# A routed decoder layer on one core: the routing's normalisation on ScalarE and its TensorE steps later in a batch, the expert block's loads in order of use, its table of tiles on 40 partitions

## The chip, the cores and the metric

The kernel runs on one core of a Trainium2 chip. What counts is the device time in microseconds of one execution. An engine is named as in the profile: PE is TensorE (PEld its weight loads), DVE is VectorE, ACT is ScalarE, POOL is GpSimd, SP is SyncE, which here only starts transfers.

## The reference, cut to what matters

One decoder layer, 16 batches of 100 tokens of width 128, float32. The cross attention has 16 heads and 1444 context rows per batch; the feed-forward part is a mixture of 16 experts of which each token takes two, plus a shared expert that every token passes through.

```python
x = x + attn(layernorm(x), WQ, WK, WV)                       # banded self-attention
x = x + xattn(layernorm(x), ctx, ctx, mask, ...)             # 16 heads, 1444 rows of context
x = x + ffn(layernorm(x), ...)

def ffn(x, ...):                                             # xf: 1600 x 128
    logits = xf @ Wg                                         # 16 experts
    _, topi = top_k(logits, 2)
    gates = softmax(where(mask_of(topi), logits, -inf))
    for e in range(16):
        h = silu(xf @ W1[e] + b1[e]) * (xf @ W11[e] + b11[e])
        y = y + (h @ W2[e] + b2[e]) * gates[:, e, None]
    z = silu(xf @ Ws1 + bs1) * (xf @ Ws11 + bs11) @ Ws2 + bs2
    return y + z
```

## The kernel before

The self-attention takes about the first 130 us, the cross attention lasts until about 1320 us, and the block of the experts is the rest.

**Cross attention.** A batch has 1600 rows (100 queries by 16 heads), cut into 12 row tiles of 128 and a 13th of 64 (`probs_half`). For each tile TensorE forms the scores in two halves (L1624); VectorE adds POOL's mask bias and takes the row's extreme (L1521, one instruction a half, and the second hands out `nmax`); ScalarE takes the exponentials (L1465); VectorE the reciprocal of the row sums (L1586); POOL multiplies (L1417, L1419). Then come the steps: pairs of row tiles make six groups, and a group has 6 or (the last group, with the half tile) 12 steps. A step transposes on TensorE (L1642), ScalarE writes the upper half of the split value (`pT_hi`, L1474) and VectorE the lower one (`pT_lo`, L1533), and three steps later TensorE multiplies by the context (L1674, L1670). A lowering of a step has the number of its step below: "step 28" is the 29th of 42.

Each engine runs a written list. `tensor_order` (L105) sorts TensorE's items by a fraction `at` of a batch; n is an item's place in that list, ORDER. `act_order`, `dve_order` and `pool_order` sort their own items by n plus an offset in places, so an offset of 2.2 means "after what belongs to the two next items of TensorE". `sync_order` does the same for SP's transfers. Waits are on counting semaphores, and each engine is in order: an instruction that waits holds all that follows it.

**The routing of batch b-1 runs within batch b**, for the 15 batches up to the last; the routing of the last one stands at the start of the expert block. TensorE projects the attention's result (0.41 of the batch); VectorE adds it to the rows (`route.rows`), takes the statistics (L429 to L435); POOL takes the root (`route_rstd`, L382); VectorE normalises (L439). TensorE transposes the rows ("turn", L407), VectorE copies them (L445), SP stores them; TensorE forms the logits (L413), VectorE copies them (L448) and finds the two largest (largest L451, places L454, floats L457, pick L461, choose L465, differ L467). ScalarE takes one exponential ("gate", L402), VectorE makes the two gate weights (total L470, inverse L473, second L476, less L479, expert L482). TensorE counts ranks (L419, L420), VectorE makes the addresses (ranks L485, rank L489, address L492, count L495), and POOL sends the rows to their experts' regions with two indirect transfers ("send", L388 to L396). Turn, logits and ranks share their PSUM banks with the projections of q and the context (`misc_bank`), which ScalarE and VectorE (L1567) empty. `ROUTE_LATE` holds the offsets of VectorE's routing steps.

**The expert block.** ScalarE starts some of its loads on its own queue, SP the weights. VectorE splits weights and tokens into upper and lower parts. Sixteen units of the shared expert follow (L2229 to L2242 on TensorE, Silu L2018 on ScalarE, L2130 and L2137 on VectorE); in each, one expert's weights are split (L1996, L1997, L2064, L2067). With unit 4 VectorE builds the tables (L2093 to L2115): which expert owns each of 40 tiles, and where each tile starts. The tables are computed on 128 partitions with the 640 pairs of tile and expert along each row. Then the loop of 40 gathered tiles (L2155 to L2189 on VectorE): every fourth slot VectorE splits four tiles of x (L2155), computes their owners, ids and gates ("meta", L2161 to L2166, six small instructions), and then lowers the hidden tile (L2183) that TensorE's second matmul (L2290) reads. POOL scatters the results (L1966), and a last pass adds them.

## Time and profile before

| | us |
|---|---|
| median of 3 runs | 1489.99 (1489.0 to 1493.08) |
| profiled execution | 1488.46 |
| its span | 1486.7 |
| busy TensorE / VectorE / ScalarE / POOL, share of the span | 94% / 75% / 59% / 61% |
| mean granted clock of TensorE | 0.981 |

The span runs from the first to the last instruction of the profiled execution. A row of a window below begins with the stretch and its length in us, then the busy time of each engine with its count of instructions, TensorE's granted clock (1.00 is 2.4 GHz), the DMA engines' busy share and GB/s. A row of time begins with its start and its length in us; the arrow `out<-in` names the tiles; what stands in brackets at its end is how long the engine stood idle before it and what ended that.

### The profile page before, as it was taken

Reading aid. Unit: us, or ns where it says so; the run is one execution under the profiler, and the core shown is the slowest. Engines: PE = TensorE matmul, PEld = TensorE weight load, DVE = VectorE, ACT = ScalarE, POOL = GpSimd, SP = SyncE. Lnnn points to the kernel's source line nnn. Section 1 sums busy time; section 2 is a strip of 40 time slices with the busy share of each in tenths; the row PEclk is TensorE's granted clock in tenths of the full one; section 3 lists DMA queues with packets and bytes.
Section 4 is the critical chain, followed back from the end, with each engine's and each line's share of the span. In section 5 each row is a group of like instructions: output and inputs, shape, how many; then the busy total and the mean of one; then the engine's idle time right before and its main releaser. Section 6 shows DMA issues by size and latency. Waiting matters only on the chain. (4 is left out here: it accounts for less than half of the span.)

```text
span 1486.7 us, 29684 instructions
## 1 busy us (share of the span) xinstructions
PE 1398.3 (94%) x10217; PEld 1341.1 (90%) x10217; DVE 1114.5 (75%) x2887; ACT 875.3 (59%) x1643; POOL 904.2 (61%) x970
## 2 busy tenths in 40 slices
PE   7789999999999999999999999999999999967785
PEld 5689999999999999999999999999999999956674
DVE  6667787878787777777777877787878786759565
ACT  5556565656565665565565656565656565646453
POOL 2566566666666666666666666666666676534353
PEclk9899999999999999999999999999999999988998
DMA  4334251423233242414141413131313121035212
GB/s 125 83 104 126 74 150 45 127 62 113 70 87 103 66 130 63 126 50 135 50 126 53 134 46 119 49 117 50 117 50 114 40 79 37 20 98 169 78 55 90
DMA packets 164810, 131.20 MB, mean 88 GB/s; under 512 B 79189, under 2 KB 158822, under 8 KB 164150
## 3 DMA queue, kind: packets, MB, share of 16 engines
q1 hardware_dynamic: 160228, 122.78, 29.3%
q0 software_dynamic: 3360, 5.47, 1.2%
q8 instruction: 83, 1.36, 0.4%
q10 hardware_dynamic: 1074, 1.05, 0.2%
q14 instruction: 65, 0.53, 0.1%
HBM read 96.08 MB, written 38.34 MB: 90 GB/s over the span
## 5 line engine op out<-in xcount | busy, mean ns | idle before, releaser
L1474 ACT CAST pT_hi<-banks 128x512 fp32r<-128x512 f32 (+1 forms) x672 | 358.5, 538 | 411.4 <-PE banks L1642 400.8
L1533 DVE TENSOR_TENSOR pT_lo<-banks,pT_hi 128x512 fp32r<-128x512 f32 (+1 forms) x576 | 356.4, 625 | 226.6 <-ACT pT_hi L1474 222.4
L1417 POOL TENSOR_SCALAR probs<-probs,row_inv 128x1408 f32<-128x1408 f32 x192 | 278.0, 1448 | 244.7 <-DVE row_inv L1586 242.1
L1410 POOL TENSOR_SCALAR bias<-mask,c_all 128x1444 f32<-128x1444 uint8 (+1 forms) x208 | 306.5, 1474 | 119.3 <-DVE nmax L1521 77.6
L1642 PE MATMUL banks<-ident,probs 128*128 128x128 f32 (+1 forms) x2304 | 365.5, 274 | 3.7 <-POOL probs L1419 2.8
L1674 PE MATMUL banks<-pT_hi,ctx_hi 128*128 128x256 f32 (+1 forms) x1056 | 327.8, 310 | 5.1 <-DVE ctxT_lo L1553 5.1
L1465 ACT ACTIVATE probs<-probs,nmax 128x1448 f32<-128x1448 f32 x192 | 289.7, 1509 | 36.0 <-DVE nmax L1521 34.7
L1674 PE MATMUL banks<-pT_hi,ctx_lo 128*128 128x256 f32 (+1 forms) x1056 | 302.4, 286 | 0.0
L1674 PE MATMUL banks<-pT_lo,ctx_hi 128*128 128x256 f32 (+1 forms) x1056 | 301.8, 286 | 0.0
L1642 PEld LDWEIGHTS banks<-ident,probs 128*128 128x128 f32 (+1 forms) x2304 | 269.9, 140 | 18.7 <-DVE pT_lo L1533 7.2
L1624 PE MATMUL banks<-ctxT_hi,qh 128*128 128x362 f32 (+1 forms) x832 | 239.9, 370 | 2.9 <-PEq L623 2.8
L1674 PEld LDWEIGHTS banks<-pT_hi,ctx_hi 128*128 128x128 f32 x1056 | 200.7, 190 | 10.2 <-issue 9.2
L1624 PE MATMUL banks<-ctxT_hi,ql 128*128 128x362 f32 (+1 forms) x832 | 206.8, 330 | 0.0
L1624 PE MATMUL banks<-ctxT_lo,qh 128*128 128x362 f32 (+1 forms) x832 | 206.7, 330 | 0.0
L1674 PEld LDWEIGHTS banks<-pT_lo,ctx_hi 128*128 128x128 f32 x1056 | 200.0, 189 | 0.0
L1674 PEld LDWEIGHTS banks<-pT_hi,ctx_lo 128*128 128x128 f32 x1056 | 199.1, 189 | 0.0
L1521 DVE CUSTOM_DVE_ANT_0 probs<-banks,bias,nmax 128x724 f32<-128x724 f32 x192 | 184.9, 963 | 3.3 <-PE banks L1624 3.1
L1521 DVE CUSTOM_DVE_ANT_0 probs<-banks,bias 128x724 f32<-128x724 f32 x192 | 172.8, 900 | 5.8 <-PE banks L1624 4.9
L1624 PEld LDWEIGHTS banks<-ctxT_lo,qh 128*128 128x128 f32 (+1 forms) x832 | 146.7, 186 | 1.9
L1624 PEld LDWEIGHTS banks<-ctxT_hi,ql 128*128 128x128 f32 (+1 forms) x832 | 146.0, 186 | 1.9
L1624 PEld LDWEIGHTS banks<-ctxT_hi,qh 128*128 128x128 f32 (+1 forms) x832 | 126.9, 188 | 3.3 <-issue 2.9
L1966 POOL DMA_INDIRECT yk_dram<-act_out,id_col x40 | 39.1, 976 | 66.8 <-DVE act_out L2189 60.0
(320 smaller groups left out, 2081.3 us busy)
## 6 DMA issues: line engine op xcount, KB each, us to landing
mask<-mask_dram SPq DMA_DIRECT2D x192, 180.5 KB, 2.4
q_dram<-stage SPq DMA_DIRECT2D x96, 200.0 KB, 3.0
nat<-in_ctx SPq DMA_DIRECT2D x16, 704.0 KB
qh<-q_dram SPq DMA_DIRECT2D x14, 800.0 KB, 5.0
ql<-q_dram SPq DMA_DIRECT2D x14, 800.0 KB, 6.7
mask_dram<-in_mask_BxSxS_bk SPq DMA_DIRECT2D x32, 141.0 KB, 2.7
up_raw<-in_L_ffn_W SPq DMA_DIRECT2D x32, 128.0 KB, 2.3
q_dram<-stage SPq DMA_DIRECT2D x32, 100.0 KB, 2.0
```

What stands on the lines that cost most here:

```text
L1410: pool.tensor_scalar(bias[(t + b) % 2][0:n, 0:SK], masks[s][0:n, :], MASKED, c_all[0:n, b, t:t + 1], ALU.mult, ALU.add).then_inc(bias_read ...
L1417: pool.tensor_scalar(prob(j)[0:n, 0:FIRST], prob(j)[0:n, 0:FIRST], rinv[0:n, s:s + 1], 1.0, ALU.mult, ALU.mult)
L1465: act.activation(prob(j)[0:n, 0:SKP], prob(j)[0:n, 0:SKP], ACT.Exp, bias=nmax[0:n, 1, s:s + 1], scale=-1.0, accum_out=rsum[0:n, s:s + 1]). ...
L1474: act.copy(pT_hi[tslot(b, j)][:, 0:w], banks[:, T_BANK + j % 2, 0:w]).then_inc(turned_hi, 1)
L1521: dve.tensor_tensor_reduce(prob(t)[0:n, cs].rearrange("p (a k) -> p a k", a=2), src, bias[(t + i) % 2][0:n, cs].rearrange("p (a k) -> p a ...
L1533: dve.tensor_tensor(p_lo, turn, p_hi.bitcast(F32), ALU.subtract).then_inc(turned_lo, 1)
L1624: last = pe.matmul(banks[0:m, S_BANK + c, 0:CW], qpart[:, i, rows], kpart[:, c * CW:(c + 1) * CW], start=first, stop=qpart is ql)
L1642: last = pe.transpose(banks[0:m, T_BANK + j % 2, at_col:at_col + 128], prob(t)[:, c0:c0 + m], ident[:, :])
L1674: last = pe.matmul(banks[:, out_bank(g), 0:w], stationary[:, k, :], moving[tslot(b, j)][:, cs], start=(k == 0 and stationary is ctx_hi[i] ...
L1966: pool.indirect_dma_start(yk_dram[:, :], bass.IndirectOffsetOnAxis(ap=id_col[:, i:i + 1], axis=0), ys[i % YSLOTS], None).then_inc(ys_out[i ...
```

## The change

The routing: VectorE's normalise becomes "shift", one column of minus mean times root, and ScalarE normalises with it as bias and the root as scale, at the projection's place plus 12. TensorE's turn waits for that. In a batch the turn goes from 0.825 to 0.875, the logits from 0.875 to 0.93, the ranks from 0.02 to 0.055 of the batch after; ScalarE's gate and VectorE's total to expert get earlier offsets behind the logits.

The expert block: the loads of tokens and biases leave ScalarE's queue and stand between the weights on SP, in the order of their use. ScalarE begins with the normalisation of the last batch, the splits and a Silu on a column nobody reads (`warm`). Casts of constants go from VectorE to POOL. The cast and the split of the biases move from before the loop and unit 2 to units 3 and 4. The tables are computed at unit 2 with the 40 tiles on partitions; a matmul with ones ahead of unit 6 spreads them over all partitions and into one row, and VectorE takes them out at unit 7. Meta goes to the end of its slot, behind the lowering of the hidden tile and the result.

```diff
-        turn += [(at, kind, bb, 0) for at, kind, bb in ((0.825, "turn", b - 1), (0.875, "logits", b - 1),
-                                                        (0.02, "ranks", b - 2)) if bb < NB - 1]
+        turn += [(at, kind, bb, 0) for at, kind, bb in ((0.875, "turn", b - 1), (0.93, "logits", b - 1),
+                                                        (0.055, "ranks", b - 2)) if bb < NB - 1]
...
-    "project": ((2.2, "stats"), (3.2, "aggregate"), (4.2, "epsilon"), (11.2, "normalise")),
+    "project": ((2.2, "stats"), (3.2, "aggregate"), (4.2, "epsilon"), (9.2, "shift")),
     "turn": (),
     "logits": ((2.2, "largest"), (2.7, "places"), (3.2, "floats"), (3.7, "pick"), (4.2, "choose"), (4.7, "differ"),
-               (9.2, "total"), (9.7, "inverse"), (10.2, "second"), (10.7, "less"), (11.2, "expert")),
+               (7.2, "total"), (7.4, "inverse"), (7.7, "second"), (8.2, "less"), (8.4, "expert")),
...
-            out.append((n + 7.0, "gate", b, 0))
+            out.append((n + 5.4, "gate", b, 0))
+        elif kind == "project" and b < NB - 1:
+            out.append((n + 12.0, "normalise", b, 0))
...
+def route_normalise(act, r, b):
+    act.wait_ge(r.routed, routed(b, "shift"))
+    act.wait_ge(r.x2_stored, 16 * (b + 1))
+    act.activation(r.rows[:, 0:D], r.rows[:, 0:D], ACT.Identity, bias=r.shift, scale=r.rstd).then_inc(r.normed, 1)
...
-    pe.wait_ge(r.routed, routed(b, "normalise"))
+    pe.wait_ge(r.normed, b + 1)
...
-    elif name == "normalise":
+    elif name == "shift":
         dve.wait_ge(r.rstd_made, b + 1)
-        dve.wait_ge(r.x2_stored, 16 * (b + 1))
-        dve.tensor_scalar(r.rows[:, 0:D], r.rows[:, 0:D], r.moments[:, 0:1], r.rstd, ALU.subtract, ALU.mult)\
-            .then_inc(r.routed, 1)
+        dve.scalar_tensor_tensor(r.shift, r.moments[:, 0:1], -1.0, r.rstd, ALU.mult, ALU.mult).then_inc(r.routed, 1)
...
+                sp.dma_start(t_raw[:, 0:CT], t_dram[:, 0:CT]).then_inc(t_in[0], 16)
+                load(0, Ws1[:, 0:HID], Ws11[:, 0:HID], Ws2[0:HID, :])
+                for n, shared in enumerate((bs1, bs11)):
+                    sp.dma_start(bs_rows[:, n, :], shared.rearrange("(m p) -> m p", p=128)).then_inc(e_small_in, 16)
+                sp.dma_start(bs2_col[:, :], bs2.rearrange("(p a) -> p a", a=1)).then_inc(e_small_in, 16)
+                load(1, Ws1[:, HID:], Ws11[:, HID:], Ws2[HID:, :])
+                sp.wait_ge(route.t_stored, 16 * (NB - 1))
+                sp.dma_start(t_raw[:, CT:NTOK - S], t_dram[:, CT:NTOK - S]).then_inc(t_in[1], 16)
+                load(2, W1[0], W11[0], W2[0])
+                sp.wait_ge(b_cleared, 1)
+                for r in (0, LO_ROW):
+                    sp.dma_start(b_raw[r:r + NE, 0:HID], b1).then_inc(e_bias_in, 16)
+                    sp.dma_start(b_raw[r:r + NE, HID:2 * HID], b11).then_inc(e_bias_in, 16)
+                    sp.dma_start(b_raw[r:r + NE, 2 * HID:], b2).then_inc(e_bias_in, 16)
+                for e in range(1, NE):
                     load(2 + e, W1[e], W11[e], W2[e])
...
+                route_rstd(pool, route, NB - 1)
...
+                pool.memset(ones40[:, :], 1.0).then_inc(e_consts, 1)
+                pool.wait_ge(e_consts, 3)
...
+                route_normalise(act, route, NB - 1)
                 t_split(0)
                 split_hi(0, SHARED[0])
                 route_odds(act, route, NB - 1)
-                split_hi(1, SHARED[1])
+                act.activation(warm[:, :], route.gap, ACT.Silu)
                 act.wait_ge(b_ready, 1)
                 act.copy(bs_cols[:, :, :], bank(7, width=2 * HT, a=2)).then_inc(b_copied, 1)
-                act.wait_ge(e_bias_in, 16 * 6)
-                act.copy(b_both[:, :], b_raw[:, :]).then_inc(b_hi_done, 1)
+                split_hi(1, SHARED[1])
...
+                    if n == 3:
+                        act.wait_ge(e_bias_in, 16 * 6)
+                        act.copy(b_both[:, :], b_raw[:, :]).then_inc(b_hi_done, 1)
...
-                link(dve.tensor_copy(ramp[:, :], ramp_i[:, :]))
-                link(dve.tensor_copy(pads_f[:, :], pads_i[:, :]))
-                link(dve.tensor_copy(part[:, 0:1], part_i[:, :]))
...
                 def tables():
-                    link(dve.tensor_scalar(part[:, 1:2], part[:, 0:1], float(LO_ROW), -float(LO_ROW), ALU.is_ge, ALU.mult))
-                    link(dve.tensor_tensor(part[:, 2:3], part[:, 0:1], part[:, 1:2], ALU.add))
-                    link(dve.tensor_scalar(dump[:, :], ramp[:, :], part[:, 0:1], 2 * NTOK - FAR, ALU.add, ALU.add))
+                    rows = slice(0, NSLOT)
                     link(dve.tensor_scalar(tiles_e[:, 1, :], tiles_e[:, 0, :], ROUND, None, ALU.add))
                     link(dve.tensor_scalar(firsts[0][:, 9:9 + NE], tiles_e[:, 1, :], ROUND, 128.0, ALU.subtract, ALU.mult))
-                    link(dve.tensor_scalar(jump[:, :], firsts[0][0:1, 9:9 + NE], -1.0, float(REGION), ALU.mult, ALU.add))
+                    dve.tensor_scalar(tiles_e[:, 2, :], firsts[0][:, 9:9 + NE], -1.0, float(REGION), ALU.mult, ALU.add)
                     for n, step in enumerate((1, 2, 4, 8)):
                         a, b = firsts[n % 2], firsts[1 - n % 2]
                         link(dve.tensor_tensor(b[:, 9:9 + NE], a[:, 9:9 + NE], a[:, 9 - step:9 + NE - step], ALU.add))
-                    tall = [128, NSLOT, NE]
-                    link(dve.tensor_tensor(reached[:, :, :], ramp[:, :].unsqueeze(2).to_broadcast(tall),
-                                           firsts[0][:, 9:9 + NE].unsqueeze(1).to_broadcast(tall), ALU.is_ge))
-                    link(dve.tensor_reduce(owner[:, :], reached[:, :, :], AX.X, ALU.add))
-                    link(dve.tensor_scalar(owner[:, :], owner[:, :], NE - 1.0, None, ALU.min))
+                    link(dve.tensor_scalar(reached[:, :], firsts[0][rows, 9:9 + NE], part[rows, 1:2], None, ALU.is_le))
+                    link(dve.tensor_reduce(tile_of[:, 0:1], reached[:, :], AX.X, ALU.add))
+                    dve.tensor_scalar(spread[:, 0, :], ident[rows, rows], tile_of[:, 0:1], None, ALU.mult)
+                    link(dve.tensor_tensor(reached[:, :], reached[:, :], tiles_e[rows, 2, :], ALU.mult))
+                    link(dve.tensor_reduce(tile_of[:, 1:2], reached[:, :], AX.X, ALU.add))
+                    link(dve.tensor_scalar(tile_of[:, 1:2], tile_of[:, 1:2], part[rows, 1:2], float(DUMMY), ALU.add, ALU.min))
+                    dve.tensor_scalar(spread[:, 1, :], ident[rows, rows], tile_of[:, 1:2], None, ALU.mult)\
+                        .then_inc(spread_set, 1)
+
+                def tables_out():
+                    dve.wait_ge(table_ready, 1)
+                    dve.tensor_copy(start_i[:, :], bank(5, rows=1, width=2 * NSLOT)[:, NSLOT:]).then_inc(starts_set, 1)
+                    link(dve.tensor_scalar(owner[:, :], bank(5, width=NSLOT), NE - 1.0, None, ALU.min))
                     dve.tensor_copy(owner_i[:, :], owner[0:1, :]).then_inc(owners_set, 1)
                     dve.tensor_scalar(owned[:, :], owner[:, :], part[:, 2:3], None, ALU.is_equal).then_inc(owned_set, 1)
-                    link(dve.tensor_tensor(beyond[:, :, :], reached[0:1, :, :],
-                                           jump[:, :].unsqueeze(1).to_broadcast([1, NSLOT, NE]), ALU.mult))
-                    link(dve.tensor_reduce(start_f[:, :], beyond[:, :, :], AX.X, ALU.add))
-                    link(dve.tensor_tensor(start_f[:, :], start_f[:, :], ramp[0:1, :], ALU.add))
-                    dve.tensor_scalar(start_i[:, :], start_f[:, :], float(DUMMY), None, ALU.min).then_inc(starts_set, 1)
...
-                    if n == 2:
+                    if n == 4:
...
-                    if n == 4:
+                    if n == 2:
                         tables()
+                    if n == 7:
+                        tables_out()
...
                     if i % 4 == 1 and i // 4 + 1 < XG:
                         x_split(i // 4 + 1)
-                        meta(i // 4 + 1)
...
                                                  y_part[k % 2], ALU.mult, ALU.add).then_inc(ys_done, 1)
+                    if i % 4 == 1 and i // 4 + 1 < XG:
+                        meta(i // 4 + 1)
...
+                    if n == 6:
+                        pe.wait_ge(spread_set, 1)
+                        pe.matmul(bank(5, width=2 * NSLOT), ones40[:, :], spread[:, :, :].rearrange("p a n -> p (a n)"),
+                                  start=True, stop=True).then_inc(table_ready, 1)
```

## Rows read from the trace of the kernel before

**Rows 1.** Windows: busy us (count) PE, PEld, DVE, ACT, POOL; clock, DMA share, GB/s.

```profile
360.00:752.00 392.00, 386.45 (x2903) 377.09 (x2902) 303.08 (x758) 239.06 (x420) 254.86 (x251) 1.00 0.32 91
...
1329.40:1379.90 50.50, 35.65 (x144) 30.38 (x145) 43.25 (x93) 33.13 (x68) 22.85 (x25) 0.84 0.54 160
1379.90:1470.00 90.10, 79.87 (x475) 67.26 (x475) 55.14 (x188) 45.38 (x128) 46.29 (x71) 0.97 0.20 55
```

**Rows 2.** Waits of the whole span: us in total, times, longest us.

```profile
PE banks L407 <- DVE stage L1567: 7.6, 13, 0.6
...
PE banks L2290 <- DVE turned L2183: 7.2, 10, 1.2
```

**Rows 3.** Timeline of TensorE around the turn, and in an undisturbed step.

```profile
750.50 0.60 PE L1642 MATMUL banks<-ident,probs 128*128 128x128 f32 x4
751.72 0.31 PE L407 MATMUL banks<-ident,route_rows 100*128 100x100 f32 x1 [0.62 <-DVE stage L1567]
751.81 0.37 PE L1674 MATMUL banks<-pT_hi,ctx_hi 128*128 128x256 f32 x1
...
769.86 0.60 PE L1642 MATMUL banks<-ident,probs 128*128 128x128 f32 x4
770.21 0.37 PE L1674 MATMUL banks<-pT_hi,ctx_hi 128*128 128x256 f32 x1
```

**Rows 4.** The steps' transposes by line L1642: what they waited for.

```profile
  POOL probs_half L1419: 3.6, 16
```

**Rows 5.** Timeline of the half tile's chain at the end of a batch.

```profile
762.24 0.69 DVE L1533 TENSOR_TENSOR pT_lo<-banks,pT_hi 128x512 fp32r<-128x512 f32 x1 [0.57 <-ACT pT_hi L1474]
...
764.41 0.96 DVE L1521 CUSTOM_DVE_ANT_0 probs_half<-banks,bias,nmax 64x724 f32<-64x724 f32 x1
...
768.18 0.89 DVE L1521 CUSTOM_DVE_ANT_0 probs<-banks,bias 128x724 f32<-128x724 f32 x1
...
769.07 0.15 DVE L1586 RECIPROCAL row_inv<-row_sum 64x1 f32<-64x1 f32 x1
...
769.31 1.43 POOL L1417 TENSOR_SCALAR probs_half<-probs_half,row_inv 64x1408 f32<-64x1408 f32 x1 [1.96 <-DVE row_inv L1586]
...
769.43 0.68 DVE L1533 TENSOR_TENSOR pT_lo<-banks,pT_hi 128x512 fp32r<-128x512 f32 x1
...
771.13 0.44 PE L1642 MATMUL banks<-ident,probs 128*128 128x128 f32 x2
```

**Rows 6.** Timeline of VectorE: largest to differ, back to back, last batch.

```profile
1324.16 0.18 DVE L451 MAX8 route_top<-route_logits 100x8 f32<-100x16 f32 x1
1324.37 0.09 DVE L454 MATCH_VALUE_LOAD route_place<-route_top,route_logits 100x8 f32 x1
...
1324.65 0.17 DVE L457 CAST route_few<-route_place 100x2 f32<-100x2 uint32 x1
1324.86 0.19 DVE L461 TENSOR_TENSOR route_pick<-route_numbers,route_few 100x32 f32<-100x32 f32 x1
...
1325.18 0.15 DVE L467 TENSOR_TENSOR route_few<-route_top 100x1 f32<-100x1 f32 x1
```

**Rows 7.** Timeline of VectorE: less and address beside POOL's normalisation.

```profile
769.19 0.16 DVE L479 TENSOR_TENSOR route_rows<-route_few,route_rows 100x1 f32<-100x1 f32 x1
...
770.24 0.52 DVE L492 SCALAR_TENSOR_TENSOR route_address<-route_few 100x2 uint32<-100x2 f32 x1
```

**Rows 8.** Timeline of ScalarE: the table load ahead of the first Silu.

```profile
1331.89 1.28 ACT L2018 ACT_TABLE_LOAD   x1 [1.07 <-PE banks L2231]
```

**Rows 9.** Timeline of VectorE: first and last of the tables' 19 instructions.

```profile
1346.02 0.15 DVE L2095 TENSOR_SCALAR part<-part 128x1 f32<-128x1 f32 x1
...
1352.35 0.17 DVE L2115 TENSOR_SCALAR start_i<-start_f 1x40 int32<-1x40 f32 x1
```

**Rows 10.** Timeline of VectorE: the first of meta's six, and the lowering behind.

```profile
1413.96 0.18 DVE L2161 TENSOR_TENSOR meta_new<-xs,owner 128x4 f32<-128x4 f32 x1
...
1414.80 0.42 DVE L2183 TENSOR_TENSOR turned<-banks,turned 128x256 fp32r<-128x256 f32 x1
```

More of the change, by code:

```diff
@@ L355, in __init__ @@
         self.gap, self.odds, self.total, self.gate = (few[:, n:n + 1] for n in range(15, 19))
-        self.var_eps = few[:, 19:20]
+        self.var_eps, self.shift = few[:, 19:20], few[:, 20:21]
         self.ids = self.address[:, 0:1].bitcast(I32)
@@ L1497, in _ @@
                         route_odds(act, route, b)
+                    elif kind == "normalise":
+                        route_normalise(act, route, b)
             @block.vector
@@ L1773 @@
 ROUND = 8388608.0
-NCONST = 9
+NCONST = 14
 def experts(nc, W1, b1, W11, b11, W2, b2, Ws1, bs1, Ws11, bs11, Ws2, bs2,
@@ L1809, in experts @@
         dump = sb("dump", [128, NSLOT])
-        reached = sb("reached", [128, NSLOT, NE])
-        beyond = sb("beyond", [1, NSLOT, NE])
-        start_f, start_i = sb("start_f", [1, NSLOT]), sb("start_i", [1, NSLOT], I32)
-        jump = sb("jump", [1, NE])
+        reached, tile_of = sb("reached", [NSLOT, NE]), sb("tile_of", [NSLOT, 2])
+        spread, ones40 = sb("spread", [NSLOT, 2, NSLOT]), sb("ones40", [NSLOT, 128])
+        warm = sb("warm", [S, 1])
+        start_i = sb("start_i", [1, NSLOT], I32)
         up_raw = [sb(f"up_raw{i}", [128, 2 * HID]) for i in range(RAWS)]
@@ L1849, in experts @@
         padded = sem("padded")
+        spread_set, table_ready = sem("spread_set"), sem("table_ready")
         hi_done, split_done = sem("hi_done"), sem("split_done")
@@ L1892, in load @@
                         .then_inc(w_in[i % RAWS], 16)
-                for n in range(2):
-                    cs = slice(n * HID, (n + 1) * HID)
-                    load(n, Ws1[:, cs], Ws11[:, cs], Ws2[cs, :])
-                for e in range(NE):
+                sp.dma_start(t_raw[:, 0:CT], t_dram[:, 0:CT]).then_inc(t_in[0], 16)
[13 more added lines that the diff above has]
+                for e in range(1, NE):
                     load(2 + e, W1[e], W11[e], W2[e])
@@ L1944, in _ @@
                     pool.memset(firsts[n][:, 0:9], 0.0).then_inc(e_consts, 1)
-                route_rstd(pool, route, NB - 1)
                 pool.memset(padding[:, :], 0.0).then_inc(e_consts, 1)
+                pool.memset(ones40[:, :], 1.0).then_inc(e_consts, 1)
+                pool.wait_ge(e_consts, 3)
+                pool.tensor_copy(pads_f[:, :], pads_i[:, :]).then_inc(e_consts, 1)
+                pool.tensor_copy(part[:, 0:1], part_i[:, :]).then_inc(e_consts, 1)
+                pool.tensor_copy(ramp[:, :], ramp_i[:, :]).then_inc(e_consts, 1)
+                pool.wait_ge(e_consts, 10)
+                pool.tensor_scalar(part[:, 2:3], part[:, 0:1], float(LO_ROW), -float(LO_ROW), ALU.is_ge, ALU.mult)\
+                    .then_inc(e_consts, 1)
+                pool.wait_ge(e_consts, 11)
+                pool.tensor_tensor(part[:, 2:3], part[:, 0:1], part[:, 2:3], ALU.add).then_inc(e_consts, 1)
+                pool.tensor_scalar(part[:, 1:2], part[:, 0:1], 128.0, 1.0, ALU.mult, ALU.mult).then_inc(e_consts, 1)
+                pool.tensor_scalar(dump[:, :], ramp[:, :], part[:, 0:1], 2 * NTOK - FAR, ALU.add, ALU.add)\
+                    .then_inc(e_consts, 1)
                 route_send(pool, route, NB - 1)
-                pool.wait_ge(e_consts, NCONST - 3)
                 pool.wait_ge(pads_set, 1)
@@ L1972, in _ @@
             def _(act):
-                act.dma_start(t_raw[:, 0:CT], t_dram[:, 0:CT]).then_inc(t_in[0], 16)
-                act.wait_ge(route.t_stored, 16 * (NB - 1))
-                act.dma_start(t_raw[:, CT:NTOK - S], t_dram[:, CT:NTOK - S]).then_inc(t_in[1], 16)
-                for n, shared in enumerate((bs1, bs11)):
-                    act.dma_start(bs_rows[:, n, :], shared.rearrange("(m p) -> m p", p=128)).then_inc(e_small_in, 16)
-                act.dma_start(bs2_col[:, :], bs2.rearrange("(p a) -> p a", a=1)).then_inc(e_small_in, 16)
-                act.wait_ge(b_cleared, 1)
-                for r in (0, LO_ROW):
-                    act.dma_start(b_raw[r:r + NE, 0:HID], b1).then_inc(e_bias_in, 16)
-                    act.dma_start(b_raw[r:r + NE, HID:2 * HID], b11).then_inc(e_bias_in, 16)
-                    act.dma_start(b_raw[r:r + NE, 2 * HID:], b2).then_inc(e_bias_in, 16)
                 def t_split(n):
@@ L2070, in _ @@
                 last = NB - 1
-                for name in ("stats", "aggregate", "epsilon", "normalise"):
+                for name in ("stats", "aggregate", "epsilon", "shift"):
                     route_vector(dve, route, last, name)
@@ L2087, in _ @@
                     route_vector(dve, route, last, name)
+                dve.wait_ge(e_consts, NCONST)
                 dve.tensor_copy(pads[:, NE:NE + 1], pads_f[:, NE:NE + 1])
```

4 lines of the change are left out of this document (2 added, 2 removed).

## The prediction

> **What bounds the kernel now.** I read the busy time by stage first, then TensorE's waits over the whole span, then the order of time around the places that the change touches. In cross attention TensorE works 386.45 of 392.00 us [rows 1]: whatever delays it there is lost for good, and a shorter instruction on another engine wins nothing unless TensorE waited for it. In the loop of the shared experts (second stretch of [rows 1]) VectorE has 43.25 of 50.50 us, TensorE 35.65: VectorE is the bound. In the loop of the gathered tiles (third stretch) it is TensorE again, 79.87 of 90.10. So three questions: where does TensorE wait for the routing, what does VectorE stop doing between shared units, and what lies ahead of TensorE in the tile loop.
>
> Two waits answer the first and the third: 13 waits at the routing's transposition (L407) and 10 at the tile loop's lower matmul (L2290), 7.6 and 7.2 us in all [rows 2].
>
> **The change, part by part**
>
> *1. The turn goes from .825 to .875 of a batch.* Today L407 stands three places behind the last projection of q, shares its bank, and waits for VectorE's lowering of it (L1567): the step's transposes start at 750.50, L407 runs at 751.72 after .62 of idling, the values follow at 751.81 [rows 3]. That is 1.31 from transposes to values, where an undisturbed step has .35 (769.86 to 770.21). So .96 goes there; about .1 of it is L407's own work and stays. The new place is that of the logits now, where no projection of q is pending and the list of waits has none. The logits move on into a stretch where, by part 3, TensorE waits for something else anyway. Gain .92 x 13 = 12.0; ends .58 x 13 = 7.6 (the idle time alone, [rows 2]) and .96 x 13 = 12.5.
>
> *2. Normalise goes to ScalarE.* VectorE's long instruction leaves, a "shift" of one column comes, and ScalarE gets one instruction of 100x128 a batch. Nobody on TensorE waited for normalise but in the last batch; ScalarE has 239.06 of 392.00 us busy [rows 1], and the turn stands .46 of a batch behind the projection (some 36 us: those 392 us are five batches). I cost it at nothing; if that cover were gone it would be some .3 in front of one of ScalarE's casts (an estimate: 128 elements a row, where 724 take VectorE .96 in [rows 5]), 16 x .3 = 5 at the worst. The stores of x1 and t on SP and POOL's scatter follow the turn by some 4 to 5 us more and are needed a batch later: nothing.
>
> *3. What the later logits do to VectorE.* This is the decisive part. At one place in a batch TensorE waits for the row tile of 64 rows: 3.6 us over 16 batches [rows 4]. Little, but it says that the chain that makes this tile arrives just after TensorE does: it has no slack. The chain is, in [rows 5]: lowering of step 24 (762.24), then the two score halves of that tile, the second at 764.41, then Exp on ScalarE, two more lowerings, the first score half of the next batch (768.18), the reciprocal (769.07), POOL's normalisation (from 769.31), TensorE at 771.13. Today the routing's largest, places, floats, pick and choose lie ahead of the lowering at 762.24, where VectorE idles. In the new order they lie between it and the second score half: recip, largest, half, places, floats, lowering 25, pick, choose, half. Back to back the five take 1324.16 to 1325.18, 1.02 [rows 6]; places alone .28, pick and choose together .32, and these two hold the engine whatever lies between. "Differ" leaves the place, .1. So +.5 to +.92; I take .7, as the two short ones overlap with their neighbours. Then differ and ScalarE's gate stand ahead of that tile's Exp: at differ's .15 and a small activation I take +.15 (0 to .35). Then total and inverse stand ahead of the reciprocal, where one stood before: +.15 (0 to .25). Sum +1.0 a batch (.5 to 1.5).
>
> *4. A held VectorE.* In the new order the reciprocal is followed by second, less, expert and then the lowering of step 28, and this one releases TensorE's next step. With T the reciprocal's start, POOL starts its normalisation at T+.24 (769.07, 769.31) and is at it for 1.43. What a small VectorE instruction with two operands of SBUF does when it comes behind such a start is shown by the address: it began at 770.24 and took .52, until 770.76, when POOL's 769.31+1.43 had just ended; "less" at 769.19, before POOL's start, took .16 [rows 7]. In the new order second must come between, and what depends on it follows some .2 later: less comes at T+.26 to T+.32, just behind POOL, and would sit until T+1.67. The lowering of step 28 (.68 long, at T+.36 today, [rows 5]) then ends at about T+2.4 where TensorE, released by POOL, would want it at about T+2.06: +.4; and ScalarE's next Exp and cast move with it, another +.4 (0 to .6) two steps on. So +1.8 a batch if less is held, +1.0 if not. Over 14 full batches and about half of one: 14 x 1.8 + .8 = 26, or 14 x 1.0 + .7 = 14.7.
>
> The Trainium skill, SBUF — State Buffer, "SBUF: two separate sides", states that VectorE and GpSimd share a port pair as an exclusive lock, taken by whoever starts first for the whole instruction, and that a VectorE instruction with two SBUF inputs needs it against a reading GpSimd instruction. The address's .52 agrees. By that rule the sum hangs on which of less and POOL starts first: held gives the forecast, not held the first rival.
>
> *5. Ahead of the shared experts.* ScalarE loads a table of 1.28 in front of the first Silu, after TensorE's first result [rows 8]; "warm" puts it where ScalarE waits. Three casts of VectorE leave the path, .15 each (as the small ones in [rows 9]). -1.8 (-1.0 to -2.8). The loads go in order of use on SP: the tokens before the first weights, the bias loads after the third set; the first unit needed none of the later ones, so nothing, up to +.5 if SP's issues hold the second set of weights.
>
> *6. Tables.* Today VectorE builds them between units 4 and 5 without a stop, 1346.02 to 1352.52, 6.50 [rows 9], and VectorE is the bound there. The new ones are 14 small instructions and 4 after a matmul: at .19 each, start to start (.15 to .17 long, each waits for the one before), 3.4. -3.1, and the pipeline behind it doesn't run dry any more, -.4 (0 to -.9). Parts 5 and 6: -5.3 (-4 to -6.8). The matmul is one in a stretch where TensorE idles 15 us [rows 1]: nothing.
>
> *7. Meta.* Six small instructions, 1413.96 to 1414.80, stand ahead of the lowering that TensorE's L2290 waits for [rows 10]. They go behind it. Nine such groups, .84 each: -7.6; ends .7 x 9 = 6.3 (the wait alone, [rows 2]) and 9.7 with as much drain as part 1 shows (.96-.62 more at most, of which I take .24). Behind it they delay the next lowering of x and the next group's ids, a slot or more ahead of use: nothing; if not, the gain halves.
>
> **Sum.** The profiled execution took 1488.46 (span 1486.7 and 1.76 around it), 1.5 under the median of the runs. 1488.46 - 12.0 + 26 - 5.3 - 7.6 = 1489.6. The signs cancel: 25 us of gains and 26 of loss.
>
> **The rivals**
>
> (a) Less gets in ahead of POOL, as today: 14.7 in place of 26, 1488.46 - 12.0 + 14.7 - 5.3 - 7.6 = 1478. For it: the margin is under .1. Against: second and less depend on each other.
>
> (b) The chain has room after all (the five instructions fit where VectorE waits for ScalarE's casts): no loss, 1463.5. For it: VectorE is idle 89 us in 392 [rows 1]. Against: [rows 4], the wait is there in every batch.
>
> (c) Slower: the address, which has the same operands as less, is held too. POOL's new order puts a mask bias of 1.5 us ahead of the routing's send, right where the address now comes, about .05 in front of it by my count of starts (an estimate); the lowering of step 29 stands behind it and TensorE's next step behind that. Held, it adds some .87 a batch, 14 x .87 = 12: 1501. It decides as soon as the address comes .05 later. In general the change is a loss beyond 4.5 us as soon as parts 3 and 4 cost over 2.1 a batch.
>
> (d) The gain of part 1 isn't there, because the turn finds a new wait at .875 (shift, rstd and normalise are by then long done, so hardly): 1501.
>
> **How the numbers follow.** 0.3%, 4.5 us, is about what a measurement of this kernel can tell from no change. Forecast .45, with a range of its own from 1483 to 1496 (.7 for within 0.3%, .15 on either side); (a) .30; (b) .07; (c) .13; (d) .02; the rest unnamed. Faster: .45 x .15 + .29 + .07 = .42. Slower: .45 x .15 + .15 = .22, and the same .36. The range goes from 1474, below (a), to 1501, the middle of (c); left out are (b), half of (c) and the tail of (a), about 2 in 10.
>
> **What would show it.** L407's wait for L1567 gone from TensorE's list (part 1). In its place TensorE's waits at L1642 for POOL's half tile 14 to 25 us instead of 3.6, or for VectorE's lowering (parts 3, 4); "less" at 1.3 or longer (part 4) or .16 (a); the address at 1 or more (c). The table load ahead of the first shared unit (part 5); no gap of 6.5 in the shared loop (6); L2290's wait for VectorE gone (7). The prediction is wrong if TensorE's share of cross attention stays at 98% or over: then (b).

## The result, and the profile after

The changed kernel takes 1494.38 us (median; 1493.0 to 1496.3), the one before 1489.99: a ratio of 1.0028, with a 95% interval from 1.0016 to 1.0039. The forecast was no change, 1489.6; the change is a small loss, 4.4 us, inside the likeliest case's own range and on the other side of zero. The profiled execution of the changed kernel took 1495.3 with a span of 1493.6.

The nearly unchanged sum hides two large parts, and both can be read off. The window of the same stretch of cross attention (columns as in [rows 1]) shows TensorE less busy, 381.08 of 392.00 us where it had 386.45:

```profile
360.00:752.00 392.00, 381.08 (x2872) 373.07 (x2871) 303.81 (x752) 235.16 (x417) 254.03 (x250) 1.00 0.33 91
```

Its waits over the whole span name what came in. L407's wait for the last q of [rows 2] is gone from the list. These are there now (L1651 are the steps' transposes, L1542 VectorE's lowering):

```profile
PE banks L1651 <- DVE pT_lo L1542: 26.8, 29, 1.9
...
PEld banks L1651 <- POOL probs_half L1426: 25.4, 15, 2.0
...
PE banks L1651 <- POOL probs_half L1426: 1.4, 1, 1.4
...
PE banks L2320 <- DVE turned L2207: 0.7, 2, 0.4
```

The first two largely cover the same stretches, once for the matmuls (PE) and once for their weight loads (PEld), so they don't add up. The matmuls of the kernel before hardly waited at this place (of the 3.6 of [rows 4] 3.2 are weight loads):

```profile
PE banks L1642 <- POOL probs_half L1419: 0.4, 1, 0.4
...
PE banks L1642 <- DVE pT_lo L1533: 0.2, 1, 0.2
```

The last line of the first list is the tile loop's lower matmul: 0.7 us where [rows 2] had 7.2.

A batch shows it in order of time (the same batch as [rows 5], whose rows answer to these one by one):

```profile
769.05 0.69 DVE L1542 TENSOR_TENSOR pT_lo<-banks,pT_hi 128x512 fp32r<-128x512 f32 x1 [1.07 <-ACT pT_hi L1481]
...
769.91 1.45 POOL L1424 TENSOR_SCALAR probs<-probs,row_inv 128x1408 f32<-128x1408 f32 x1 [1.69 <-DVE row_inv L1595]
...
770.89 0.49 DVE L464 CAST route_few<-route_place 100x2 f32<-100x2 uint32 x1
...
772.22 0.96 DVE L1530 CUSTOM_DVE_ANT_0 probs_half<-banks,bias,nmax 64x724 f32<-64x724 f32 x1
...
777.18 0.14 DVE L1595 RECIPROCAL row_inv<-row_sum 64x1 f32<-64x1 f32 x1
...
777.41 1.44 POOL L1424 TENSOR_SCALAR probs_half<-probs_half,row_inv 64x1408 f32<-64x1408 f32 x1 [2.56 <-DVE row_inv L1595]
...
777.49 1.37 DVE L486 TENSOR_TENSOR route_rows<-route_few,route_rows 100x1 f32<-100x1 f32 x1
...
778.85 0.67 DVE L1542 TENSOR_TENSOR pT_lo<-banks,pT_hi 128x512 fp32r<-128x512 f32 x1
...
779.67 0.41 PE L1651 MATMUL banks<-ident,probs 128*128 128x128 f32 x2 [1.47 <-DVE pT_lo L1542]
...
780.64 0.16 DVE L499 SCALAR_TENSOR_TENSOR route_address<-route_few 100x2 uint32<-100x2 f32 x1
780.69 1.48 POOL L1417 TENSOR_SCALAR bias<-mask,c_all 128x1444 f32<-128x1444 uint8 x1 [1.51 <-DVE nmax L1530]
...
781.45 0.73 DVE L502 TENSOR_TENSOR route_counts<-route_counts,route_chosen 100x16 bf16<-100x16 bf16 x1
...
782.44 0.28 PE L1679 MATMUL banks<-pT_lo,ctx_lo 108*128 108x256 f32 x1
...
783.04 0.44 PE L1651 MATMUL banks<-ident,probs 128*128 128x128 f32 x2 [0.32 <-DVE pT_lo L1542]
...
856.23 1.44 POOL L1424 TENSOR_SCALAR probs_half<-probs_half,row_inv 64x1408 f32<-64x1408 f32 x1 [2.57 <-DVE row_inv L1595]
```

Four things are to be seen. From the lowering of step 24 to POOL's half tile it takes 8.36 (769.05 to 777.41) where it took 7.07. "Less" begins .08 behind POOL's start and ends at 778.86, with POOL's 777.41 + 1.44 = 778.85: it is held, in 14 of the 15 batches, 1.36 each. The lowering of step 28 comes behind it, and TensorE idles 1.47 for that lowering and .32 two steps on. And one more is held that the prediction counted among the short ones: floats (L464), .49 where it took .17 in [rows 6]; it ends at 771.38, and POOL's normalisation of the tile before ends at 771.36. From one half tile to the next it is 78.82 (777.41 to 856.23); before, 77.78:

```profile
847.09 1.45 POOL L1417 TENSOR_SCALAR probs_half<-probs_half,row_inv 64x1408 f32<-64x1408 f32 x1 [1.98 <-DVE row_inv L1586]
```

(that is a row of before, and the one ahead of it stands in [rows 5] at 769.31).

In the expert block the table load lies ahead of the first unit, and the tables take 1358.73 to 1361.47 at unit 2 and 1372.78 to 1373.35 at unit 7, 3.3 in all, where [rows 9] had 6.5:

```profile
1346.02 1.28 ACT L2024 ACT_TABLE_LOAD   x1
...
1358.73 0.17 DVE L2118 TENSOR_SCALAR tiles_e<-tiles_e 128x16 f32<-128x16 f32 x1
...
1361.47 0.62 DVE L2153 SCALAR_TENSOR_TENSOR hid<-banks,bs_cols,act_out 128x400 f32<-128x400 f32 x1
...
1372.78 0.18 DVE L2135 CAST start_i<-banks 1x40 int32<-1x40 f32 x1
...
1373.35 0.62 DVE L2144 TENSOR_SCALAR yT<-banks,bs_col 128x400 f32<-128x400 f32 x1
```

### The profile page after: what moved, and what is told of

It is laid out like the page before. It is cut to its first block and busy times, and to the rows that moved or that the text cites. A ratio compares the mean times of both kernels' runs of the same rounds, so it can differ in the third digit from the quotient of the medians.

```text
span 1493.6 us, 29707 instructions
## 1 busy us (share of the span) xinstructions
PE 1395.2 (93%) x10219; PEld 1341.6 (90%) x10219; DVE 1122.6 (75%) x2883; ACT 877.2 (59%) x1660; POOL 913.0 (61%) x978
## 3 DMA queue, kind: packets, MB, share of 16 engines
q8 instruction: 83, 1.36, 0.4%
## 5 line engine op out<-in xcount | busy, mean ns | idle before, releaser
L1542 DVE TENSOR_TENSOR pT_lo<-banks,pT_hi 128x512 fp32r<-128x512 f32 (+1 forms) x576 | 355.0, 625 | 208.3 <-ACT pT_hi L1481 204.8
L1651 PE MATMUL banks<-ident,probs 128*128 128x128 f32 (+1 forms) x2304 | 365.5, 274 | 32.0 <-DVE pT_lo L1542 26.8
L1651 PEld LDWEIGHTS banks<-ident,probs 128*128 128x128 f32 (+1 forms) x2304 | 270.0, 140 | 47.8 <-POOL probs_half L1426 25.4
```

The source lines that it names most:

```text
L1542: dve.tensor_tensor(p_lo, turn, p_hi.bitcast(F32), ALU.subtract).then_inc(turned_lo, 1)
L1651: last = pe.transpose(banks[0:m, T_BANK + j % 2, at_col:at_col + 128], prob(t)[:, c0:c0 + m], ident[:, :])
```

## The experiments

The runs were made beside the kernel before on the same chip each time, which took between 1490.1 and 1492.2 there. So the ratio is what compares them; a ratio is turned into us by 1490.

| run | ratio to before, 95% interval | us against before | against the changed kernel |
|---|---|---|---|
| the change | 1.0028 (1.0016 to 1.0039) | +4.2 | |
| expert block alone | .9905 (.9889 to .9922) | -14.2 | -18.3 |
| five steps ahead | .9947 (.9930 to .9964) | -7.9 | -12.1 |
| less behind lowering 28 | 1.0000 (.9990 to 1.0010) | 0.0 | -4.2 |
| chain clear | .9841 (.9825 to .9857) | -23.7 | -27.9 |
| meta back | 1.0075 (1.0058 to 1.0092) | +11.2 | +7.0 |
| both in one-column form | .9905 (.9889 to .9922) | -14.2 | -18.3 |
| turn alone, on before | 1.0072 (1.0055 to 1.0088) | +10.7 | |
| normalise on VectorE | 1.0027 (1.0015 to 1.0040) | +4.0 | -0.1 |
| less in one-column form | .9924 (.9907 to .9940) | -11.3 | -15.5 |
| floats in one-column form | .9999 (.9989 to 1.0009) | -0.1 | -4.3 |
| chain clear, turn back at .825 | .9925 (.9908 to .9941) | -11.2 | -15.3 |

### The expert block alone

The routing's lists, offsets and its normalise as in the kernel before; the rest as changed.

```diff
-        turn += [(at, kind, bb, 0) for at, kind, bb in ((0.875, "turn", b - 1), (0.93, "logits", b - 1),
-                                                        (0.055, "ranks", b - 2)) if bb < NB - 1]
+        turn += [(at, kind, bb, 0) for at, kind, bb in ((0.825, "turn", b - 1), (0.875, "logits", b - 1),
+                                                        (0.02, "ranks", b - 2)) if bb < NB - 1]
...
-    "project": ((2.2, "stats"), (3.2, "aggregate"), (4.2, "epsilon"), (9.2, "shift")),
+    "project": ((2.2, "stats"), (3.2, "aggregate"), (4.2, "epsilon"), (11.2, "normalise")),
...
-               (7.2, "total"), (7.4, "inverse"), (7.7, "second"), (8.2, "less"), (8.4, "expert")),
+               (9.2, "total"), (9.7, "inverse"), (10.2, "second"), (10.7, "less"), (11.2, "expert")),
...
-            out.append((n + 5.4, "gate", b, 0))
+            out.append((n + 7.0, "gate", b, 0))
```

> The expert block's part of the change alone; the routing's orders and its normalise on VectorE are those of the kernel before. Theory: the loss lies in cross attention alone and the expert block's gains are whole; by the two traces' stretches (first Silu 2.2 sooner, shared units 3.9, tile loop 6.7) 1490.0 - 12.8 = 1477. Rival: the loads on SP or the moved meta cost something that the stretches hide, and part of the 4.4 us is theirs: 1481 to 1490.

1476.61, -14.2: the expert block's gains are whole, and the routing's part costs all that is left, 4.2 + 14.2 = 18.4.

### The five steps ahead of the lowering

```diff
-    "logits": ((2.2, "largest"), (2.7, "places"), (3.2, "floats"), (3.7, "pick"), (4.2, "choose"), (4.7, "differ"),
+    "logits": ((1.2, "largest"), (1.25, "places"), (1.3, "floats"), (1.35, "pick"), (1.4, "choose"), (4.7, "differ"),
```

> The changed kernel, with largest, places, floats, pick and choose put ahead of VectorE's lowering of step 24, where it stands idle 1.07 us; all else as changed. Theory (the half tile's chain has no slack, and these five, one of them held by POOL, lie in it): the stretch from lowering 24 to the second half score falls from 3.17 to about 2.1, 1.05 in 13 batches, 1.7 in two: -17, 1477. Rival 1 (only the held floats counts, .3 to .4 a batch, 1 in two): -6, 1488. Rival 2 (the wait behind less ends last anyway and hides it): 1494.

1482.02, -12.1. The chain from lowering 24 to POOL is 7.43 instead of 8.36, so the mechanism is that of the theory; the size is short of 17. In this run's trace an ordinary batch takes 77.85 from half tile to half tile where it takes 78.82 with the change, .97 of the 1.05 that was expected, and ScalarE's gate stands .1 longer ahead of the half tile's Exp. The interval of the ratio is some 2.5 us on either side; why the rest is missing was not shown.

### Less behind the lowering of step 28

```diff
-               (7.2, "total"), (7.4, "inverse"), (7.7, "second"), (8.2, "less"), (8.4, "expert")),
+               (7.2, "total"), (7.4, "inverse"), (8.6, "second"), (8.7, "less"), (8.8, "expert")),
```

> The changed kernel, with second, less and expert put behind VectorE's lowering of step 28; all else as changed. Theory (less is held by POOL's normalisation and holds the lowering for which TensorE waits): TensorE's wait for that lowering falls from 1.47 to about 1.05, where POOL's result ends it, and the .32 two steps on goes: .4 to .75 in 14 batches, -6 to -10, 1484 to 1488. Rival (POOL's result would have come no sooner, and the held less costs nothing): 1494.

1490.10, -4.2: short of the theory's -6, which the interval still reaches. This is what the trace shows:

```profile
775.36 0.66 DVE L1542 TENSOR_TENSOR pT_lo<-banks,pT_hi 128x512 fp32r<-128x512 f32 x1
...
775.53 1.43 POOL L1424 TENSOR_SCALAR probs_half<-probs_half,row_inv 64x1408 f32<-64x1408 f32 x1 [2.57 <-DVE row_inv L1595]
...
775.95 1.02 DVE L483 TENSOR_TENSOR route_rows<-route_few 100x1 f32<-100x1 f32 x1
...
777.36 0.44 PE L1651 MATMUL banks<-ident,probs 128*128 128x128 f32 x2 [1.04 <-POOL probs_half L1426]
...
780.74 0.44 PE L1651 MATMUL banks<-ident,probs 128*128 128x128 f32 x2 [0.30 <-DVE pT_lo L1542]
```

The lowering is free, and TensorE waits for POOL, 1.04, as expected. But "second" (L483, also of two one-column operands in SBUF) is now the one that is held, 1.02 until 776.97, and it stands ahead of the next score half: the .30 two steps on stays. A held instruction was moved, not removed.

### The two in one-column form

Each routing step in its place; floats as two copies of one column, less as a subtraction whose second operand is given as the scalar.

```diff
-        dve.tensor_copy(r.expert, r.place[:, 0:2]).then_inc(r.routed, 1)
+        dve.tensor_copy(r.expert[:, 0:1], r.place[:, 0:1]).then_inc(r.routed, 1)
+    elif name == "float":
+        after("places")
+        dve.tensor_copy(r.expert[:, 1:2], r.place[:, 1:2]).then_inc(r.routed, 1)
...
-        dve.tensor_tensor(r.rows[:, LESS:LESS + 1], r.gate, r.rows[:, GATE:GATE + 1], ALU.subtract)\
+        dve.tensor_scalar(r.rows[:, LESS:LESS + 1], r.gate, r.rows[:, GATE:GATE + 1], None, ALU.subtract)\
```

> The changed kernel with every routing step in its place, but two of them in a form of one column and one tensor operand: floats as two copies of one column each, less as a subtraction of a column given as the scalar. Theory (these two are held by POOL's normalisation because of their form, and the hold is part of the loss): floats .1 and less .15 long, the chain .35 shorter a batch in 13 and 1.0 in two, and the lowering of step 28 free: -.7 a batch, 1484. Rival 1 (a one-column form is held all the same): 1494 or a little above, for one instruction more. Rival 2 (free, but the time isn't theirs): 1494 with short instructions.

1477.87 where before took 1492.15: -18.3, more than the theory's -10. The timeline shows both free at the same place beside POOL:

```profile
762.42 1.44 POOL L1427 TENSOR_SCALAR probs<-probs,row_inv 128x1408 f32<-128x1408 f32 x1 [1.69 <-DVE row_inv L1598]
...
763.41 0.15 DVE L464 CAST route_few<-route_place 100x1 f32<-100x1 uint32 x1
763.48 0.14 DVE L467 CAST route_few<-route_place 100x1 f32<-100x1 uint32 x1
...
769.68 1.44 POOL L1427 TENSOR_SCALAR probs_half<-probs_half,row_inv 64x1408 f32<-64x1408 f32 x1 [2.57 <-DVE row_inv L1598]
...
769.76 0.21 DVE L489 TENSOR_SCALAR route_rows<-route_few,route_rows 100x1 f32<-100x1 f32 x1
```

The second copy begins 1.06 behind POOL's start and takes .14; less begins .08 behind it and takes .21, where it took 1.37. So at this place beside POOL it is the form that is held. And what is left without any hold equals the expert block alone, .9905 both: the routing's part without the two holds neither wins nor loses, and all of its 18 us are the holds. In the trace that nothing is a sum of two parts: from half tile to half tile an ordinary batch takes 77.50 where it takes 77.80 with the expert block alone, and the last two batches are .5 and 1.3 longer. The next two runs have one half of that edit each, less alone and floats alone:

> The changed kernel with less alone in the one-column form, floats as changed. Theory (less's hold is most of what the two holds cost; together they were 18): less .2 long, the lowering of step 28 free, the .32 two steps on gone: -13, 1481 where the kernel before takes 1490. Rival (the chain's .41 from floats is the larger share): -5, 1489.

1481.13, -15.5, with floats at .49 as in the changed kernel.

> The changed kernel with floats alone as two copies of one column, less as changed. Theory: floats .15 twice, the chain .27 shorter a batch and about .5 in two: -5, 1489 where the kernel before takes 1490; less still 1.36. Rival (floats' hold is the larger share): -13.

1492.30, -4.3, with less at 1.36. The two add up (19.8 against 18.3, each within 2.5), and less has three quarters of it.

### The chain clear

Largest to differ ahead of the lowering of step 24, the gate ahead of ScalarE's cast of step 25, total to expert ahead of the lowering of step 27, count ahead of rank; TensorE's places as changed.

```diff
-    "logits": ((2.2, "largest"), (2.7, "places"), (3.2, "floats"), (3.7, "pick"), (4.2, "choose"), (4.7, "differ"),
-               (7.2, "total"), (7.4, "inverse"), (7.7, "second"), (8.2, "less"), (8.4, "expert")),
-    "ranks": ((1.7, "rank"), (2.2, "address"), (2.7, "count"))}
+    "logits": ((1.2, "largest"), (1.25, "places"), (1.3, "floats"), (1.35, "pick"), (1.4, "choose"), (1.45, "differ"),
+               (6.1, "total"), (6.15, "inverse"), (6.2, "second"), (6.25, "less"), (6.3, "expert")),
+    "ranks": ((1.15, "count"), (1.7, "rank"), (2.2, "address"))}
...
-            out.append((n + 5.4, "gate", b, 0))
+            out.append((n + 2.0, "gate", b, 0))
```

> The changed kernel with its TensorE places kept and all of the routing's small VectorE steps out of the chain: largest to differ ahead of the lowering of step 24, ScalarE's gate ahead of its cast of step 25, total to expert ahead of the lowering of step 27 (where VectorE idles 1.3 us), count ahead of the first row half of the next batch's second score. Theory: the whole loss goes and the turn's gain stays: 1490.0 - 12.8 - 12 = 1465. Rival (the turn's gain is not there, another wait took it): 1477. Rival (what is put into idle stretches holds later lowerings): above 1477.

1465.76 where before took 1490.12: it beats both kernels, by 23.7 and 27.9. Of TensorE's waits at the transposes, 26.8 and 1.4 with the change, this is left:

```profile
PE banks L1651 <- DVE pT_lo L1542: 2.1, 3, 1.3
...
PE banks L1651 <- POOL probs_half L1426: 1.8, 2, 1.1
```

and a batch takes 76.74:

```profile
761.42 1.45 POOL L1424 TENSOR_SCALAR probs_half<-probs_half,row_inv 64x1408 f32<-64x1408 f32 x1 [2.33 <-DVE row_inv L1595]
...
838.16 1.44 POOL L1424 TENSOR_SCALAR probs_half<-probs_half,row_inv 64x1408 f32<-64x1408 f32 x1 [2.33 <-DVE row_inv L1595]
```

That is 1.04 less than before, about what the turn's place is worth in the next section, and 2.08 less than with the change. So the held instructions can also be put right by moving them: floats and less take .17 and .16 here.

### The turn's place

```diff
-((0.875, "turn", b - 1), (0.93, "logits", b - 1),
+((0.825, "turn", b - 1), (0.93, "logits", b - 1),
```

> The changed kernel with the chain cleared, and the turn back at .825 of a batch; nothing else differs from that kernel. Theory (the wait for the last q's lowering costs TensorE 1.0 in 13 batches): 1465 + 13 = 1478. Rival (the clearing of the chain alone brought the gain, and the turn's place is worth only its idle .58): 1472.

1481.53 where before took 1491.86: 12.5 above the clear chain with the turn at .875 (.9925 against .9841). L416's wait (the turn) for the last q's lowering is back, 13 times:

```profile
PE banks L416 <- DVE stage L1576: 7.6, 13, 0.6
```

By the two traces the later place gains 1.1 to 1.2 from half tile to half tile in most of these 13 batches and .7 to 1.0 in the last four of them, .3 in the last but one of all, and it costs 1.0 in the last one (73.57 where the turn at .825 has 72.57).

The other try, on the kernel before, was a miss:

```diff
-((0.825, "turn", b - 1), (0.875, "logits", b - 1),
+((0.8268, "turn", b - 1), (0.875, "logits", b - 1),
```

> The kernel before with one edit: TensorE's turn one place later, behind the next step in place of ahead of it; logits, ranks and all of ScalarE's and POOL's orders as before. Theory (the turn waited for the lowering of the last q in 13 batches, and TensorE loses .96 there): 13 x .96 = 12.5, 1477.6. Rival (the half tile's chain runs at its own pace and eats the gain, for TensorE would only wait longer for POOL): 1488 to 1490.

1503.88 where before took 1492.15, 10.7 slower. The wait for q is gone, and a longer one came:

```profile
PE banks L1674 <- DVE route_tT L445: 17.9, 15, 1.3
```

The turn uses the bank that the next group of values takes over, and it is the last to use it before that group begins. In the kernel before the group's first values stand three places behind it, here two, and TensorE's values (L1674) wait until VectorE has copied the turn out, in 15 batches. At .875 the turn stands behind that group's start, and the group after it is ten places off. So this run doesn't test the gain; it shows that the place has to be chosen with the bank in mind.

### Normalise and meta

Normalise back on VectorE in the changed kernel:

```diff
-    "project": ((2.2, "stats"), (3.2, "aggregate"), (4.2, "epsilon"), (9.2, "shift")),
+    "project": ((2.2, "stats"), (3.2, "aggregate"), (4.2, "epsilon"), (11.2, "normalise")),
...
-        elif kind == "project" and b < NB - 1:
-            out.append((n + 12.0, "normalise", b, 0))
...
-    pe.wait_ge(r.normed, b + 1)
+    pe.wait_ge(r.routed, routed(b, "normalise"))
...
-        dve.scalar_tensor_tensor(r.shift, r.moments[:, 0:1], -1.0, r.rstd, ALU.mult, ALU.mult).then_inc(r.routed, 1)
+        dve.wait_ge(r.x2_stored, 16 * (b + 1))
+        dve.tensor_scalar(r.rows[:, 0:D], r.rows[:, 0:D], r.moments[:, 0:1], r.rstd, ALU.subtract, ALU.mult)\
+            .then_inc(r.routed, 1)
```

> The changed kernel with the normalisation back on VectorE, in one instruction at the place of the kernel before. Theory (the move to ScalarE is off every path): 1494.4, within 1.5. Rival (ScalarE's .51 in front of a cast costs, or VectorE's free time is used): 16 x .3, 1490 or 1499.

1496.50 where before took 1492.15: 1.0027 where the changed kernel has 1.0028. The move wins and costs nothing that the interval (some 2 us on either side) can tell. Meta back in its place:

```diff
                         x_split(i // 4 + 1)
+                        meta(i // 4 + 1)
...
-                    if i % 4 == 1 and i // 4 + 1 < XG:
-                        meta(i // 4 + 1)
```

> The changed kernel with meta put back between the lowering of x and that of the hidden tile. Theory (meta lay on TensorE's path in nine slots, .84 each): 1494.4 + 7 = 1501 (by the tile loop's own stretch, which became 6.7 shorter). Rival (the loop is bound by TensorE's own work and the stretch became shorter for another reason, the loads or the tables): 1494.

1504.70 where before took 1492.15, 7.0 above the changed kernel. From POOL's first to its last transfer of results the loop of tiles takes 74.71 in the changed kernel and 81.56 in this one, as before (81.58; first the changed kernel, then this run, then the kernel before):

```profile
1404.95 0.98 POOL L1999 DMA_INDIRECT yk_dram<-act_out,id_col  x1 [22.77 <-DVE act_out L2213]
...
1479.66 0.96 POOL L1999 DMA_INDIRECT yk_dram<-act_out,id_col  x1 [0.30 <-issue]
```

```profile
1407.90 0.98 POOL L1999 DMA_INDIRECT yk_dram<-act_out,id_col  x1 [23.48 <-DVE act_out L2214]
...
1489.46 0.96 POOL L1999 DMA_INDIRECT yk_dram<-act_out,id_col  x1 [0.30 <-issue]
```

```profile
1391.48 0.98 POOL L1966 DMA_INDIRECT yk_dram<-act_out,id_col  x1 [33.60 <-DVE act_out L2189]
...
1473.06 0.96 POOL L1966 DMA_INDIRECT yk_dram<-act_out,id_col  x1 [0.30 <-issue]
```

## Why the prediction was wrong, step by step

**Right.** What bounds each stage, and the mechanism of the loss. The turn (part 1): 12.0 forecast, 12.5 by the run with the turn back. Normalise (part 2): nothing, and nothing. Ahead of the shared experts, tables and meta (parts 5 to 7): 12.9 forecast, 14.2 by the run of the expert block alone; meta 7.6 and 7.0, the tables 3.4 long and 3.3. Less is held by POOL as part 4 said, and rival (a), where it isn't, is the run with less in the one-column form: 1478 forecast, 1481 there (in part by luck: less is worth 15.5 there, where (a) had 11.3, and floats is still held). The address (rival c) stays at .16.

**Wrong.** The sum of parts 3 and 4: 26 forecast. The routing's part lost 18.4 net by the run of the expert block alone, with the turn's 12.5 against it: some 31. The step that failed is the hold by POOL. The forecast had 11.3 for it (26 less rival (a)'s 14.7), for less alone; with both one-column forms 18.3 go away, so it was 7.0 too small, and one held instruction was missing from it. The rest of the loss was 14.7 in the forecast and is 12.5 by the runs: without the holds the routing's part comes to nothing, so it just eats the turn's gain. These 2.2 the other way are no more than the interval of a run, and it is luck that they make the sum look better than its largest term. Where the forecast went short:

1. *Floats, in part 3.* It was one of "the two short ones" that "overlap with their neighbours", and the bound of 1.02 came from a stretch in which POOL stood still. The new order also puts the reciprocal of the twelfth of the 13 tiles ahead of the score half, and POOL's normalisation of that tile with it, to 769.91: floats runs into it and takes .49. In the one batch shown below POOL came later still, after a mask that it had to wait for, and floats took 1.15. The rest of part 3 was right: with both holds gone the chain is 8.11 long (761.57 to 769.68), 1.04 over 7.07, where part 3 had 1.0. Floats is worth 4.3; the forecast had its hold at nothing.

```profile
1159.67 1.48 POOL L1417 TENSOR_SCALAR bias<-mask,c_all 128x1444 f32<-128x1444 uint8 x1 [2.62 <-DMA mask<-mask_dram]
...
1161.23 1.45 POOL L1424 TENSOR_SCALAR probs<-probs,row_inv 128x1408 f32<-128x1408 f32 x1
...
1161.56 1.15 DVE L464 CAST route_few<-route_place 100x2 f32<-100x2 uint32 x1
```

2. *The hold of less, in part 4.* .8 a batch was forecast, .4 at the lowering and .4 two steps on; 14 x .8 = 11. The run with less alone in the other form gives 15.5, 1.1 a batch. Its trace, laid beside that of the change with POOL's start on the half tile as the zero (771.34 here, 777.41 there), shows where:

```profile
771.34 1.43 POOL L1424 TENSOR_SCALAR probs_half<-probs_half,row_inv 64x1408 f32<-64x1408 f32 x1 [2.57 <-DVE row_inv L1595]
...
773.15 0.44 PE L1651 MATMUL banks<-ident,probs 128*128 128x128 f32 x2 [1.03 <-POOL probs_half L1426]
...
775.95 0.28 PE L1679 MATMUL banks<-pT_lo,ctx_lo 108*128 108x256 f32 x1
...
776.07 0.38 PE L1651 MATMUL banks<-ident,probs 128*128 128x128 f32 x2
```

At the lowering TensorE is .45 later with the hold (2.26 behind the zero in place of 1.81) and .42 later by the last matmul ahead of the next wait (L1679), as the forecast's .4. Two steps on it is .90 later: the trace names .32 of idling there, but the transposes begin .60 behind L1679 where they begin .12 behind it without the hold, so .48 is lost. So this wait cost the overlap of two matmuls beside the idle time, as part 1 counted it for the turn and part 4 didn't. Some .2 more is gone before the next half tile: from one to the next this batch takes 78.82 with the hold and 77.73 without it.

3. *The last batches.* Before, the last two batches have no projection of q, so no wait at the turn to be saved. From half tile to half tile they lose 2.8 and 2.9 where an ordinary batch loses 1.0 net; the forecast had 1.8 and .8 for them. By the trace this is some 3 of the 5 us by which the forecast was short; it is the same loss seen by place, not a third term. The holds are the larger part of it: in the trace with both one-column forms these two batches are 2.2 and 1.6 shorter than with the change, and floats took 1.09 in the last one. Of the rest, 1.0 in the last one goes with the turn's later place (the run with the turn back); why that place costs time there wasn't shown.

So the loss was forecast 5 too small (26 against 31). The turn gave .5 and the expert block 1.3 more than forecast, which leaves 3.1: the sum stood 1.1 over its own profiled execution, and the ratio gives 4.2.

The Trainium skill, SBUF — State Buffer, "SBUF: two separate sides", has the lock, its whole-instruction hold and its condition of who starts first; the runs agree: less, second and count each begin behind POOL's instruction and end within .02 of its end. Its condition also names instructions of VectorE in a two-port mode, and floats, with one input, could be held only by that part of it (which mode it ran in, no run shows): the prediction applied the page to less and address alone, though it could have gone through each of the moved steps.

## What to carry to other kernels

Before small instructions are moved into a chain, list what the engine that can hold them (here POOL) is doing at the new place, and which of the instructions are of a form that it held: here two instructions of under .2 cost 18 us, more than all else that the new order put into the chain (some 12.5). Then move a held one to where that engine doesn't hold it, or give it another form (one column, the second operand as the scalar); a move that isn't checked against that engine can hand the hold to its neighbour, as the run with less behind the lowering did. And a gain and a loss of the same size on two sides of one wait are worth separating: the same change with its small steps in VectorE's idle stretches is 24 us faster than the kernel before.

## What the runs showed of the hardware

A copy of 100x2 from uint32 to float was held by POOL's normalisation (.49 to 1.15 against .17), and the same copy in two of 100x1 was not (.15 and .14, begun inside POOL's instruction). A difference of two one-column operands in SBUF was held for 1.36; the same difference with one of them as the scalar took .21 at the same place. I had expected the number of tensor operands alone to decide; in these forms the number of columns did too. The .73 of count (100x16 in bf16) beside POOL's next bias, .16 before, is of the same kind: it ends at 782.18, the bias at 782.17. Nothing waited for it there, for VectorE idled .31 for ScalarE behind it.

Idle time in the list of waits was not the whole price of a wait of TensorE: .32 of it went with .48 lost behind a matmul that otherwise overlaps the next one.
